# Queries and keys that pass through DRAM: one projection per batch, spread into their roles by transfers

## The chip, the cores and the metric

The kernel runs on one core of a Trainium2 chip. The metric is device time in microseconds. The engines are TensorE (PE in the profile; PEld is its loading of weights), VectorE (DVE), ScalarE (ACT), GpSimd (POOL) and SyncE (SP), whose queue issues most of the transfers.

## The reference, cut to what matters

```python
def _L0_attn_ref(x, W_Q, W_K, W_V, W_O):            # b, s, d = 32, 256, 128;  H = 16, HD = 8
    Q = (x @ W_Q.T).reshape(b, s, H, HD).transpose(0, 2, 1, 3)
    ...
    attn = jnp.einsum('bhqd,bhkd->bhqk', Q, K) / jnp.sqrt(jnp.float32(HD))
    bias = slopes[:, None, None] * rel[None, :, :]   # rel = min(k - q, 0)
    attn = jnp.where(causal[None, None], attn + bias[None], -jnp.inf)
    attn = jax.nn.softmax(attn, axis=-1)
    out = jnp.einsum('bhqk,bhkd->bhqd', attn, V)
    return out.transpose(0, 2, 1, 3).reshape(b, s, d) @ W_O.T
...
x = x + _L0_attn_ref(_layernorm(x), ...)
x = x + _L0_ffn_ref(_layernorm(x), ...)              # RMS norm, top 2 of 8 experts, silu(a) * b @ W2
```

Everything is float32. Attention has 32 batches of 256 positions, with 16 heads of 8 dimensions each; the feed-forward layer sends each of the 8192 rows to two of eight experts.

## The kernel before

**Part A** is attention with the routing, **part B** the experts and the sum of their results. The change touches part A, and of part B only the count of one semaphore.

Part A is one software pipeline over batches. `schedule` runs `iteration(i, h, even)` for i from FIRST to LAST with h = 0 and 1; a hardware loop over two batches does the middle. An iteration works on several batches at once: in half h of iteration i, TensorE makes the scores from which the row maxima of batch i+1 come (`scores_for_max`), and the scores of batch i that go through the exponential (`scores_for_exp`), for heads 8h to 8h+7. Each engine executes its instructions in the order in which they are written; semaphores join the engines.

Scores are made four heads at a time (a "chunk"). One operand is dense: 32 partitions for each of the four heads hold that head's dimensions in three copies (the high part of the split float32 value, its low part, and the high part again), and some constant rows that bring in the position bias and the maximum. The other operand is block-diagonal (`qm`, `km`): for head g only its 32 partitions are non-zero, so one matmul over 128 partitions gives 512 columns of scores of separate heads. A bf16 matmul with a causal pattern behind each (`ident_bf`, `causal`, L812, L817, L829, L835) adds the mask. Both kinds of scores have two banks of PSUM each, `s1` and `s2`; four more banks, `X[0]` to `X[3]`, hold everything else that TensorE makes.

The operands are made in this way, for each half of a batch and for queries and keys apart:

- `project` (L792 to L800): for each of two chunks a bf16 matmul with constants (L798) and a float32 matmul of 256 columns with weights that are repeated in three copies (L799), into `X[1]` (keys) or `X[2]` (queries).
- ScalarE rounds the bank to its high part, `hi` (L460, L484). VectorE subtracts that part in the rows that hold low parts (`stack`, L539), into `ks` or `qs`.
- VectorE copies `ks` into the diagonal blocks of `km`, four copies (`masked_keys`, L547); GpSimd does so with `qs` and `qm` (`masked_queries`, L372).

The maxima (L562) are split in two parts on VectorE, transposed on TensorE (L907), copied by ScalarE to `maxT` (L456), and go by four transfers of SyncE's queue into rows of `qm` (L328). ScalarE makes the exponentials (L472, L490) into `pk1` and `pk0`; `weigh_values` (L845, L848) multiplies them with the values, ScalarE copies the sum to `oT` (L465), TensorE transposes it (L974), VectorE divides (L580, L582), TensorE transposes once more (L927), ScalarE copies to `onT` (L476), TensorE multiplies with the output weights (L949), and VectorE adds the residual (`add_attention`, L589). Every second iteration takes four tiles of rows through the router (`scaled_rows`, `transpose_rows`, `router`, `pick_step`, `count_rows`, `places_of_rows`), and GpSimd sends them to the experts' regions in DRAM (L407).

Of the kernel before, what the change touches and what calls it, by code (L numbers as in the profile page):

```python
# [15 lines left out]
def build_program(nc, x_in, wq_in, wk_in, wv_in, wo_in, const_f32, const_bf16, ln_w_in, wg_in, bg_in, w1a_in, b1_in,  # L16
# [36 lines left out]
    with ctx:  # L53
# [8 lines left out]
        cf = sb("cf", [P, 3 + P], fp32)  # L62
        minus_half, lo_rows_q, lo_rows_k = cf[:, 0:1], cf[:, 1:2], cf[:, 2:3]
        ident = cf[:, 3:3 + P]
        mv_all = sb("mv_all", [P, TILES, 2], fp32)
        xs_dram = nc.dram_tensor("expert_inputs", [(E * REGION + EMPTY_TILES) * CHUNK, ROW], fp32, kind="Internal").ap()
        ys_dram = nc.dram_tensor("expert_outputs", [2 * TILES * P + (EMPTY_TILES + E) * CHUNK, D], fp32, kind="Internal").ap()
        w1 = sb("w1", [P, E, 2, F], fp32)
# [22 lines left out]
        with ExitStack() as part_a:  # L91
# [3 lines left out]
            wq = sba("wq", [P, NC, P], fp32)  # L95
            wk = sba("wk", [P, NC, P], fp32)
            wv = sba("wv", [P, D], fp32)
            wo = sba("wo", [P, D], fp32)
            cb = sba("cb", [P, P + 8 * P + S + 2 * NC * P], bf16)
# [3 lines left out]
            pos_rows = cb[:, 9 * P:9 * P + S]  # L103
            const_q = cb[:, 9 * P + S:9 * P + S + NC * P].rearrange("p (c m) -> p c m", c=NC)
            const_k = cb[:, 9 * P + S + NC * P:].rearrange("p (c m) -> p c m", c=NC)
# [7 lines left out]
            hi = sba("hi", [P, 2, 2, S], fp32r)  # L113
            qs = sba("qs", [P, NC, S], fp32r)
            ks = sba("ks", [P, 2, NC, S], fp32r)

            qm = [sba(f"qm{i}", [P, NC, NG, S], fp32r) for i in range(2)]
# [3 lines left out]
            parts = sba("parts", [P, NT, NG, 2, 2], fp32r)  # L121
            maxT = sba("maxT", [4 * NG, 2, S], fp32r)
            pk0 = sba("pk0", [P, 2, NG, S], fp32)
# [61 lines left out]
            s1 = part_a.enter_context(nc.psum_tensor("s1", [P, 2, 512], fp32))  # L185
            s2 = part_a.enter_context(nc.psum_tensor("s2", [P, 2, 512], fp32))


            X = [part_a.enter_context(nc.psum_tensor(f"x{i}", [P, 512], fp32)) for i in range(4)]


            x_loaded = sem("x_loaded")
            rest_loaded = sem("rest_loaded")
# [10 lines left out]
            km_ready = sem("km_ready")  # L204
            qm_ready = sem("qm_ready")
            v_ps = sem("v_ps")
            v_ready = sem("v_ready")
            hi_k = sem("hi_k")
            hi_q = sem("hi_q")
            proj_k = sem("proj_k")  # L210
            proj_q = sem("proj_q")
            stack_k = sem("stack_k")
            stack_q = sem("stack_q")
# [20 lines left out]
            FIRST, LAST = -2, NB + 4  # L234
# [3 lines left out]
            def schedule(eng, iteration):  # L238
# [8 lines left out]
                with eng.Fori(STEADY, NB - 4, 2) as i:  # L247
# [4 lines left out]
                for i in range(NB - 4, LAST):  # L252
                    step(i)
# [12 lines left out]
            last_rows = (as_rows(pk0[:, :, :, :].rearrange("p c g s -> p (c g s)")),  # L266
# [16 lines left out]
            def pair_of(i, h):  # L283

                return i + 1 + h, 1 - h, 2 * i + 3 + h
# [4 lines left out]
            def _(sp):  # L290
# [4 lines left out]
                load_x(0, 2, x_loaded)  # L295

                sp.dma_start(cf[:, :], const_f32).then_inc(w_loaded, 16)
                sp.dma_start(cb[:, :], const_bf16).then_inc(w_loaded, 16)
                sp.dma_start(wq[:, :, :], wq_in).then_inc(w_loaded, 16)
                sp.dma_start(wk[:, :, :], wk_in).then_inc(w_loaded, 16)  # L300
                sp.dma_start(wv[:, :], wv_in).then_inc(w_loaded, 16)
                sp.dma_start(wo[:, :], wo_in).then_inc(w_loaded, 16)

# [6 lines left out]
                load_x(2, NB - 2, rest_loaded)  # L310

                for ab, src in enumerate((w1a_in, w1b_in)):
# [474 lines left out]
            def _(pe):  # L787
# [89 lines left out]
                def values(i, par, even):  # L877

                    if not within(i + 1):
                        return  # L880
# [495 lines left out]
```

## Time and profile before

| | us |
|---|---|
| median of 3 runs (1239.42 to 1240.45) | 1240.3 |
| the profiled execution, its own time | 1238.6 |
| its span, first to last instruction | 1236.7 |
| TensorE busy | 1092.5 (88%) |
| VectorE busy | 928.1 (75%) |
| ScalarE busy | 558.2 (45%) |
| GpSimd busy | 528.3 (43%) |

A share of the span is a mean over stages. The table of slices tells them apart: one slice is 30.9 us, so the first 25 slices or so are part A and the rest is part B. Start and length of an instruction in a timeline are in microseconds; the ends of matmuls are modelled, so one matmul's length overlaps the next one's start, and the step from start to start is what counts.

### The profile page before, as it was taken

What the parts mean: (1) busy time and instruction counts of PE and PEld (TensorE: products, weight loads), DVE (VectorE), ACT (ScalarE), POOL (GpSimd) and SP (SyncE); (2) the same over time, 40 slices, a digit from 0 to 9 for tenths busy, and PEclk for the clock granted to TensorE, in tenths of its full rate; (3) what the DMA queues carried; (4) which work ended last, traced back from release to release, by engine and by line L of the source; (5) the groups of instructions that cost most, each with busy time, mean ns of one, the idle gap of its engine ahead of it and who ended that gap; (6) DMA issues with size and microseconds to landing.
All of it is one profiled execution on the core that took longest, in us unless ns stands there. A gap on an engine that the chain in (4) does not pass through costs nothing. (4 is left out here: it accounts for less than half of the span.)

```text
span 1236.7 us, 27399 instructions
## 1 busy us (share of the span) xinstructions
PE 1092.5 (88%) x7876; PEld 774.7 (63%) x7877; DVE 928.1 (75%) x2357; ACT 558.2 (45%) x1054; POOL 528.3 (43%) x724
## 2 busy tenths in 40 slices
PE   4899999999999999999999997169999999999940
PEld 2566655655655655655555654158888888888840
DVE  5888888989989989989889985346656565665628
ACT  1455544544544544544544543034444444444425
POOL 4223254454454454554554553504334433443330
PEclk9899999999999999999999998579999999999985
DMA  9100000000000000000000000241121112111129
GB/s 311 75 3 3 3 20 7 15 19 3 17 19 3 17 19 1 19 19 1 19 19 2 20 21 19 78 159 57 54 60 54 56 55 59 54 56 54 43 96 337
DMA packets 48888, 60.18 MB, mean 49 GB/s; under 512 B 7536, under 2 KB 37360, under 8 KB 48560
## 3 DMA queue, kind: packets, MB, share of 16 engines
q1 hardware_dynamic: 39760, 40.80, 10.5%
q0 software_dynamic: 9088, 18.89, 4.6%
q8 instruction: 20, 0.33, 0.1%
q14 instruction: 20, 0.16, 0.0%
HBM read 35.54 MB, written 27.12 MB: 51 GB/s over the span
## 5 line engine op out<-in xcount | busy, mean ns | idle before, releaser
L372 POOL TENSOR_SCALAR qm<-qs 32x512 fp32r<-32x512 f32 x256 | 160.7, 628 | 232.6 <-DVE qs L539 180.4
L1125 POOL DMA_INDIRECT expert_outputs<-ys,result_now x156 | 149.4, 958 | 246.3 <-DVE ys L1227 208.7
L562 DVE TENSOR_REDUCE negmax<-s 128x2 f32<-128x512 f32 (+1 forms) x384 | 245.2, 680 | 6.4 <-issue 2.9
L1262 PE MATMUL ab_ps<-xhl,w_now 128*128 128x512 f32 x936 | 236.1, 401 | 3.2 <-DVE w_now L1221 2.7
L1198 DVE SCALAR_TENSOR_TENSOR hT<-ab_ps,bias_now,sa 128x512 f32<-128x512 f32 x156 | 117.0, 750 | 105.3 <-ACT sa L1153 66.8
L1262 PEld LDWEIGHTS ab_ps<-xhl,w_now 128*128 128x128 f32 x936 | 171.4, 190 | 37.1 <-DVE w_now L1221 4.0
L1153 ACT ACTIVATE sa<-ab_ps,bias_now 128x512 f32<-128x512 f32 x156 | 107.6, 690 | 192.4 <-PE ab_ps L1262 189.2
L490 ACT ACTIVATE pk<-s 128x512 f32<-128x512 f32 x256 | 139.5, 599 | 42.3 <-PE s L835 42.2
L1283 PEld LDWEIGHTS y_psb<-w,hT 128*128 128x128 f32 x1248 | 145.2, 192 | 4.5 <-issue 1.4
L1283 PE MATMUL y_psb<-w,hT 128*128 x1248 | 145.7, 275 | 1.0 <-DVE hT L1198 1.0
L407 POOL DMA_INDIRECT expert_inputs<-xrows,slot_now x112 | 109.7, 980 | 45.8 <-issue 34.2
L547 DVE CAST km<-ks 32x512 fp32r<-32x512 f32 x256 | 117.3, 458 | 5.5 <-DVE slot_now L680 2.9
L832 PE MATMUL s<-qm,ks 128*128 128x512 f32 x256 | 116.3, 505 | 0.5 <-ACT pk L472 0.3
L815 PE MATMUL s<-km,qs 128*128 128x512 f32 x256 | 109.2, 485 | 0.6 <-DVE negmax L562 0.6
L456 ACT CAST maxT<-x 16x256 fp32r<-16x256 f32 x64 | 23.2, 362 | 175.1 <-PE x L907 175.1
L539 DVE SCALAR_TENSOR_TENSOR ks<-hi,cf,x 128x512 fp32r<-128x512 f32 x64 | 47.8, 747 | 46.7 <-ACT hi L460 46.7
L845 PE MATMUL x<-pk,va 128*32 128x256 f32 x1024 | 81.8, 391 | 0.0
L811 PE MATMUL s<-km,qs 128*128 128x512 f32 x128 | 63.5, 517 | 19.6 <-DVE negmax L562 17.0
L798 PE MATMUL x<-cb 128*128 128x256 bf16 x256 | 71.0, 277 | 8.3 <-issue 3.7
L799 PE MATMUL x<-xnT,wk 128*128 128x256 f32 x256 | 75.8, 392 | 0.0
L799 PE MATMUL x<-xnT,wq 128*128 128x256 f32 x256 | 74.0, 385 | 0.0
L817 PE MATMUL s<-cb 128*128 128x256 bf16 x256 | 72.7, 284 | 0.0
(146 smaller groups left out, 1923.7 us busy)
## 6 DMA issues: line engine op xcount, KB each, us to landing
xg<-expert_inputs SPq DMA_DIRECT2D x39, 264.0 KB, 2.8
yg<-expert_outputs SPq DMA_DIRECT2D x32, 256.0 KB, 4.1
w<-in_dram SPq DMA_DIRECT2D x3, 2048.0 KB, 14.3
qm<-maxT SPq DMA_DIRECT2D x256, 4.0 KB
out_dram<-xs SPq DMA_DIRECT2D x16, 256.0 KB, 4.1
xs<-in_dram SPq DMA_DIRECT2D x1, 3840.0 KB, 16.7
expert_outputs<-ys,result_now POOLq DMA_INDIRECT x156, 2.2
expert_inputs<-in_dram SPq DMA_DIRECT2D x8, 264.0 KB, 4.8
```

The lines of the kernel that those rows point to most:

```text
L372: last = nc.gpsimd.tensor_scalar(qm[buf][32 * head:32 * head + 32, 2 * h:2 * h + 2, head, :], qs[32 * head:32 * head + 32, 2 * h:2 * h + 2 ...
L407: nc.gpsimd.indirect_dma_start(xs_dram, bass.IndirectOffsetOnAxis(slots[:, choice, t:t + 1], 0), rows[:, t, choice, :], None).then_inc(sca ...
L490: nc.scalar.activation(pk0[:, u - 1, 2 * b:2 * b + 2, :].rearrange("p h q -> p (h q)"), s2[:, b, :], ACT.Exp).then_inc(exp_ready, 1)
L547: last = nc.vector.tensor_copy(km[32 * head:32 * head + 32, 2 * p:2 * p + 2, head, :], ks[32 * head:32 * head + 32, par, 2 * p:2 * p + 2, :])
L562: reduce(dst, src, AX.X, ALU.max, negate=True).then_inc(max_ready, 1)
L799: last = nc.tensor.matmul(dst, w[:, ch, :], xnT[:, par, :], start=False, stop=True)
L815: nc.tensor.matmul(s1[:, b, :], qs[:, c, P:S], km[:, c, 2 * b:2 * b + 2, :], start=True, stop=False)
L832: nc.tensor.matmul(s2[:, b, :], ks[:, par, c, 0:P], qm[par][:, c, 2 * b:2 * b + 2, :], start=True, stop=False)
L1125: nc.gpsimd.indirect_dma_start(ys_dram, bass.IndirectOffsetOnAxis(result_now[:, 1 - s, t:t + 1], 0), ys[:, 1 - s, t, :], None).then_inc(y_ ...
L1198: stt(hT[:, s, c, :], ab_ps[c % 2][1][:, :], bias_now[:, s, FC + c:FC + c + 1], sa[:, c % 2, :], ALU.add, ALU.mult).then_inc(h_ready, 1)
L1262: last_i = nc.tensor.matmul(ab_ps[c % 2][ab][:, :], w1_now[:, s, wpart, ab, c * P:(c + 1) * P], xhl[:, s, xpart, :], start=m == 0, stop=m ...
L1283: last_i = nc.tensor.matmul(y_psb[o][:, t * D:(t + 1) * D], hT[:, o, c, t * P:(t + 1) * P], w2[:, bass.ds(e[0] * F + c * D, D)], start=c = ...
```

## The change

**Projection.** `project` runs once per batch: two float32 matmuls of 256 columns (L823, L824), with weights whose columns are sorted by dimension first and head behind it (`by_dim`), each into half of `X[1]`. The constants' matmuls go. ScalarE rounds the bank once (`hi`, L530) and VectorE subtracts once (`lo`, `low_parts`, L581).

**Role image in DRAM.** For each parity of the batch there is a DRAM tensor `image` of six blocks of 32 rows of 4 KB: query low, query high twice, key high twice, key low. SyncE writes the two low blocks with one transfer of 256 KB (`write_roles`, L368), ScalarE's queue writes the high blocks with two (`write_high`, L498), right behind its copy L530. Reads, all from SyncE's queue: `read_dense` fills 96 partitions of `qd` or `kd` in one transfer (384 KB); `read_masked` fills the diagonal blocks of half of `km` or `qm` in four transfers of 48 KB. The constant rows (positions, ones) sit in partitions 96 to 127 and are loaded once at the start, through a copy in DRAM. A batch thus has 3 writes of 256 KB, 2 dense reads and 16 masked ones, and two transfers (L402) of the maxima in place of eight. `masked_keys`, `masked_queries` and `stack` are gone; `qm` has one buffer instead of two.

**Banks.** `s1` and `s2` become six banks `sc`, used in turn: the scores for the maximum u = 0, 1, 2 take pairs 0, 2, 1, those for the exponential take pairs 1, 0, 2. The mask is written first, and the scores are added to it. For everything else two banks are left: `X[1]` for projections, weighed values and the router, `X[0]` for the transpositions, values and output.

**Order.** The pipeline is one iteration longer at its front (FIRST = -3). Both calls of `weigh_values` of a half batch now stand at the start of the next half, around the scores for the maximum. `x`, the experts' weights and the empty rows are loaded piece by piece in the first iterations (`load_more`).

```diff
-                def project(q, par, p):
-                    w, const = ((wk, const_k), (wq, const_q))[q]
-                    for c in range(2):
-                        ch = 2 * p + c
-                        dst = X[1 + q][:, c * S:(c + 1) * S]
-                        nc.tensor.matmul(dst, const[:, ch, :], pos_rows, start=True, stop=False)
-                        last = nc.tensor.matmul(dst, w[:, ch, :], xnT[:, par, :], start=False, stop=True)
-                    last.then_inc(proj_q if q else proj_k, 1)
+                def project(par):
+                    nc.tensor.matmul(X[1][:, 0:S], wq[:, :], xnT[:, par, :], start=True, stop=True)
+                    nc.tensor.matmul(X[1][:, S:2 * S], wk[:, :], xnT[:, par, :], start=True, stop=True).then_inc(proj_ps, 1)
...
+                def write_high(n, par):
+                    wait(act, qd_placed, 16 * (n - 1))
+                    wait(act, kd_placed, 16 * (n - 1))
+                    act.sem_inc(turn_w, 1)
+                    for p in range(2):
+                        wait(act, km_placed[p], 64 * (n - 1))
+                        wait(act, qm_placed[p], 64 * (n - 1))
+                        act.sem_inc(turn_w, 1)
+                    act.wait_ge(hi_ready, n + 1)
+                    for w in range(2):
+                        act.dma_start(blocks(par, 1 + 2 * w, 3 + 2 * w, 1),
+                                      hi[:, w, :].bitcast(fp32).unsqueeze(1).to_broadcast([P, 2, S])).then_inc(image_written, 16)
...
+                def low_parts(n):
+                    dve.wait_ge(hi_ready, n + 1)
+                    wait(dve, image_written, 48 * n)
+                    tt(lo[:, :, :], X[1][:, :].rearrange("p (w s) -> p w s", w=2), hi[:, :, :].bitcast(fp32),
+                       ALU.subtract).then_inc(lo_ready, 1)
...
+                    if h == 0 and within(i + 1):
+                        sp.wait_ge(image_written, 48 * (i + 2))
+                        wait(sp, s1_ps, 12 * i + 12)
+                        read_masked(km, 3, 1 - par, 1, km_placed[1])
...
+                    if h == 0 and within(i):
+                        wait(sp, s2_ps, 12 * i)
+                        read_masked(qm, 0, par, 1, qm_placed[1])
+                    if h == 0 and within(i + 1):
+                        read_dense(kd, 3, 1 - par, kd_placed)
+                    if h == 1 and within(i + 2):
+                        sp.wait_ge(image_written, 48 * (i + 3))
+                        wait(sp, s1_ps, 12 * i + 18)
+                        read_masked(km, 3, par, 0, km_placed[0])
+                        read_dense(qd, 0, par, qd_placed)
...
+            def bank1(u, b):
+                return sc[:, 2 * (0, 2, 1)[u] + b, :]
+            def bank2(u, b):
+                return sc[:, 2 * (1, 0, 2)[u] + b, :]
```

Where this moves work is seen in the order of the instructions. TensorE, first half of an even iteration in the loop, before (`s` are the score banks, L799 the projections):

```order
L845 MATMUL x<-pk,va 32x256 x4
L848 MATMUL x<-pk,va 32x128 x4
...
L811 MATMUL s<-km,qs 128x512
L812 MATMUL s<-cb 128x512
...
L798 MATMUL x<-cb 128x256
L799 MATMUL x<-xnT,wk 128x256
L798 MATMUL x<-cb 128x256
L799 MATMUL x<-xnT,wk 128x256
...
L949 MATMUL x<-wo,onT 128x128 x2
```

The same stretch of the changed kernel, from the first weighed values to the end of the half (L861 are scores, L829 and L832 masks, L991 the output product, L1024 the transposition of `oT`):

```order
L871 MATMUL x<-pk,va 32x256 x4
L874 MATMUL x<-pk,va 32x128 x4
...
L861 MATMUL sc<-km,qd 128x512 x2
L871 MATMUL x<-pk,va 32x256 x4
L874 MATMUL x<-pk,va 32x128 x4
...
L823 MATMUL x<-xnT,wq 128x256
L824 MATMUL x<-xnT,wk 128x256
...
L991 MATMUL x<-wo,onT 128x128 x2
...
L861 MATMUL sc<-qm,kd 128x512 x2
L1024 MATMUL x<-cf,oT 128x128 x4
```

Sixteen matmuls of 256 columns per batch have become two, both groups of weighed values stand at the front, and L1024 stands at the end of the half, behind L991, in the same bank `X[0]`.

ScalarE, the same half of the changed kernel (L516 copies the weighed values, L530 the projections; before, L476 came right behind the first two exponentials L472):

```order
L516 COPY oT<-x 128x512
...
L526 CAST maxT<-x 16x256
...
L530 CAST hi<-x 128x512
...
L498 DMA roles<-hi 128x2x256 x2
...
L510 ACTIVATE pk<-sc 128x512
...
L510 ACTIVATE pk<-sc 128x512
...
L540 COPY onT<-x 128x256
```

Between the first two exponentials and the copy L540 now stand L526, L530, the two transfers and two more exponentials; TensorE's L991 reads what L540 writes.

## Rows read from the trace of the kernel before

**Rows 1.** Page, part 2: TensorE's busy tenths and the transfer rate, in 40 slices.
```profile
PE   4899999999999999999999997169999999999940
...
GB/s 311 75 3 3 3 20 7 15 19 3 17 19 3 17 19 1 19 19 1 19 19 2 20 21 19 78 159 57 54 60 54 56 55 59 54 56 54 43 96 337
```
**Rows 2.** Window of the loop: span, busy (count) by engine, clock, DMA share, GB/s.
```profile
400.00:500.00 100.00, 95.14 (x729) 58.69 (x729) 88.67 (x246) 49.38 (x103) 50.69 (x75) 1.00 0.05 15
```
**Rows 3.** Timeline, TensorE, over two batches: start, length, work, idle before.
```profile
399.83 0.50 PE L811 MATMUL s<-km,qs 128*128 128x512 f32 x1
...
423.84 0.50 PE L811 MATMUL s<-km,qs 128*128 128x512 f32 x1
...
424.87 0.38 PE L907 MATMUL x<-cf,parts 128*16 128x128 f32 x2
...
427.50 0.48 PE L815 MATMUL s<-km,qs 128*128 128x512 f32 x1
...
428.31 0.27 PE L798 MATMUL x<-cb 128*128 128x256 bf16 x1
...
428.85 0.27 PE L798 MATMUL x<-cb 128*128 128x256 bf16 x1
...
432.08 0.64 PE L845 MATMUL x<-pk,va 128*32 128x256 f32 x8
...
432.87 0.66 PE L974 MATMUL x<-cf,oT 128*128 128x128 f32 x4
433.37 0.38 PE L981 MATMUL x<-cf,xn 128*128 128x128 f32 x2
...
435.12 0.51 PE L811 MATMUL s<-km,qs 128*128 128x512 f32 x1 [0.58 <-DVE negmax L562]
...
446.60 0.50 PE L811 MATMUL s<-km,qs 128*128 128x512 f32 x1
```
**Rows 4.** Groups by form: the constants' matmuls (count, busy, mean ns, idle before).
```profile
L798 PE MATMUL x<-cb 128*128 128x256 bf16 x256 | 71.0, 277 | 8.3 <-issue 3.7 <-DVE on L582 1.3 <-ACT xnT L499 0.5
```
**Rows 5.** Groups by form: copies and subtractions removed; last, one maximum of scores.
```profile
L547 DVE CAST km<-ks 32x512 fp32r<-32x512 f32 x256 | 117.3, 458 | 5.5 <-DVE slot_now L680 2.9
L539 DVE SCALAR_TENSOR_TENSOR ks<-hi,cf,x 128x512 fp32r<-128x512 f32 x64 | 47.8, 747 | 46.7 <-ACT hi L460 46.7
L460 ACT CAST hi<-x 128x512 fp32r<-128x512 f32 x64 | 37.5, 587 | 69.0 <-PE x L799 69.0
...
L562 DVE TENSOR_REDUCE negmax<-s 128x2 f32<-128x512 f32 x256 | 162.9, 678 | 1.0 <-PE s L817 0.9
```
**Rows 6.** Timeline, ScalarE, in a half batch of the loop.
```profile
403.95 1.10 ACT L472 ACTIVATE pk<-s 128x512 f32<-128x512 f32 x2
404.92 0.40 ACT L476 COPY onT<-x 128x256 f32<-128x256 f32 x1
```
**Rows 7.** Timeline, SyncE's queue at the start.
```profile
0.71 0.44 SPq L292 DMA_DIRECT2D xs<-in_dram  x1
1.20 0.46 SPq L297 DMA_DIRECT2D cf<-in_dram  x1
```
**Rows 8.** Page, part 6: KB of one transfer, us to landing.
```profile
out_dram<-xs SPq DMA_DIRECT2D x16, 256.0 KB, 4.1
expert_inputs<-in_dram SPq DMA_DIRECT2D x8, 264.0 KB, 4.8
```
**Rows 9.** Timeline, TensorE: its first matmul and two long waits.
```profile
11.92 0.66 PE L981 MATMUL x<-cf,xn 128*128 128x128 f32 x2 [11.92 <-DVE xn L524]
...
29.51 0.47 PE L811 MATMUL s<-km,qs 128*128 128x512 f32 x1 [2.25 <-DVE negmax L562]
...
38.98 0.77 PE L811 MATMUL s<-km,qs 128*128 128x512 f32 x1 [2.46 <-DVE negmax L562]
```
**Rows 10.** Window behind the second of these waits; columns as in rows 2.
```profile
43.00:45.00 2.00, 2.00 (x7) 0.96 (x5) 0.71 (x2) 1.04 (x2) 0.00 (x0) 0.50 0.03 6
```
**Rows 11.** Timeline, TensorE: the first transposition of part B.
```profile
811.05 1.12 PE L1272 MATMUL xt_ps<-cf,xg 128*128 128x128 f32 x4 [23.76 <-DMA xg<-expert_inputs]
```

More of the change, by code:

```diff
@@ new lines, in masks_for_exp, with scores @@
+                def masks_for_exp(i, h, u):
+                    freed = (6 * (2 * i + h + 1) + 5, 6 * (2 * i + h + 2) + 1, 6 * (2 * i + h + 2) + 3)[u]
+                    for b in range(2):
+                        pe.wait_ge(max_ready, cap(freed + b, 6 * HALVES))
+                        if isinstance(i, int):
+                            wait(pe, exp_ready, 6 * (2 * i + h - 1) + 2 * u + 1 + b)
+                        mask(bank2(u, b), causalT, u, 0)
+                def scores(bank_of, dense, masked, par, p, u, done):
+                    for b in range(2):
+                        block = slice(0, P) if (u == 0) == (dense is qd) else slice(P, S)
@@ L916, in iteration @@
-                    if within(i):
-                        scores_for_exp(i, g_e, h, par, 0)
+                    for_max(1)
+                    if h == 0 and within(i + 2):
+                        wait(pe, oT_ready, 2 * i)
+                        if ends:
+                            wait(pe, lo_ready, i + 2)
+                        pe.wait_ge(xnT_ready, i + 3)
+                        project(par)
+                    if h == 1 and sends_at(i, even):
+                        pe.wait_ge(oT_ready, cap(2 * i + 1, HALVES))
+                        count_rows(i)
@@ L935, in iteration @@
[L935 to L945 removed]
+                    for_max(2)
                     if h == 0 and within(i - 2):
@@ L948, in iteration @@
                         for t in range(NT):
-                            last = nc.tensor.matmul(X[3][:, S + t * D:S + (t + 1) * D], onT[:, t * P:(t + 1) * P], wo[:, :],
+                            last = nc.tensor.matmul(X[0][:, S + t * D:S + (t + 1) * D], onT[:, t * P:(t + 1) * P], wo[:, :],
                                                     start=True, stop=True)
                         last.then_inc(y_ps, 1)
-                    if h == 1 and not even:
-                        values(i, par, even)
@@ L1339, in layout_constants, with by_dim @@
                    + TILES * q[:, None, None]).astype(np.uint32)
-    return f32, b16, route, route16, empty.view(np.float32), result_rows
-def wide(w, np):
-    out = np.zeros((128, 4, 4, 32), w.dtype)
-    wt = w.T.reshape(128, 4, 4, 8)
-    for copy in range(3):
-        out[:, :, :, 4 + 8 * copy:12 + 8 * copy] = wt
-    return out.reshape(128, 4, 128)
+    return f32, b16, rows, route, route16, empty.view(np.float32), result_rows
+def by_dim(w):
+    return w.T.reshape(128, 4, 4, 8).transpose(0, 3, 2, 1).reshape(128, 128)
 def kernel(L0_attn_x, L0_attn_W_Q, L0_attn_W_K, L0_attn_W_V, L0_attn_W_O, L0_ffn_ln_w, L0_ffn_Wg, L0_ffn_bg, L0_ffn_W1a,
```

597 lines of the change are left out of this document (291 added, 306 removed).

## The prediction, on record before the changed kernel was seen on the chip

> **What bounds the kernel now.** I read the table of slices first: TensorE is busy nine tenths in nearly every slice of part A and of part B, with a dip between them, and the transfers carry a few GB/s in part A behind the start [rows 1]. A window inside the loop is sharper: TensorE 95.1 of 100 us at the full clock, VectorE 88.7, ScalarE 49, the transfer engines 0.05 [rows 2]. So TensorE sets the pace and VectorE follows closely. The timeline gives the period: the first score matmul of a pair of batches starts at 399.83, that of the next pair at 446.60 [rows 3], so **a batch takes 23.4 us**; the waits in between are short, such as the 0.58 us before 435.12. Part B, from the transposition at 811.05 on [rows 11], has the same instructions after the change; I keep its 425.7 us to the end of the span, and the drain of part A before it.
>
> **TensorE's work.** L798 counts 256, 8 per batch, and behind each stands a float32 matmul of 256 columns [rows 4]. From one such pair to the next is 0.54 us (428.31 to 428.85), of which the float32 matmul, four passes to the constants' one, is 0.43 [rows 3]. Eight pairs are 4.3 us per batch; the two float32 matmuls that replace them are 0.9. **TensorE loses 3.4 us per batch.** The scores stay, 12 matmuls of 512 columns and 12 masks per half. Two of them with full masks took 1.03 us (423.84 to 424.87), two with half masks 0.81 (427.50 to 428.31) [rows 3]; two groups of the first and four of the second kind are 5.3 us per half. I take the order with the masks first at the same price.
>
> **The other engines.** VectorE loses 8 copies of 458 ns and 4 subtractions of 747 ns and gains one of these: 3.66 + 2.99 - 0.75 = 5.9 us per batch. ScalarE loses three casts of 587 ns and gains two issues of transfers [rows 5]. GpSimd loses its eight masked copies. None of these is the bound by its sum, so they pay only through waits.
>
> TensorE's sum is not the result either: with two banks in place of four outside the scores, and another order on ScalarE, new waits appear. I laid the halves out in order, with the rows' durations: one `weigh_values` 0.79 (432.08 to 432.87), transposition of the maxima 0.35, of `oT` 0.5 (432.87 to 433.37) [rows 3], two exponentials 1.1, a half bank's copy 0.4 [rows 6], a full bank's 0.59, two maxima 1.3 (678 ns each, overlapping) [rows 5].
> *First half, even.* TensorE ends the first exponential scores at 3.6 us, the projection at 5.6. ScalarE: `oT` until 3.4, exponentials until 4.7, `maxT` until 5.1, `hi` from 5.8 to 6.4, then two issues. No row shows an issue on ScalarE's queue. The nearest is SyncE's, 0.44 us long and 0.49 from one to the next [rows 7]. Bounds: nothing (it runs beside the exponentials), and 1.0 us each, twice SyncE's price. I take 0.5, since it is the same form of transfer. ScalarE is then free at 7.45, its exponentials end at 8.55, and `onT` at 8.9. TensorE reaches the output product at 7.4, so **it waits 1.6 us for `onT`**. It ends the last scores at 10.1, transposes `oT`, and the next half's `weigh_values` waits for the last exponential at 11.1. This half takes 11.1 us.
> *Second half, even.* The values wait for `maxT` until 5.15 (0.4 us), the router's rows for VectorE's `scaled_rows` until 7.3 (0.25); router and transposition end at 10.5.
> *First half, odd.* VectorE has the twelve small steps of the router's choice in it. Its `add_attention` starts at 10.4 only; the transposition of `oT` goes to the bank that this reads, so it starts at 10.85, and the half takes 11.5.
> *Second half, odd.* 9.2, set by the last exponential.
> The four make 42.3 for two batches: **21.2 us per batch against 23.4**. With an issue of nothing it is 20.7 (the odd half is set by VectorE in any case), with 1.0 us each 22.0. Over 31 batches (the first is thin) 2.2 x 31 = 68 us are saved; the bounds are 84 and 43.
>
> **The transfers, and what hides them.** A batch moves 3 x 256 + 2 x 384 + 16 x 48 KB = 2.3 MB where it moved 32 KB. At the 311 GB/s of the first slice [rows 1] that is 7.6 us of 21.2. SyncE issues 21 transfers, 21 x 0.49 = 10.3 us of its queue [rows 7]. The chain with a deadline goes from the projection (5.6 in the first half) to the first scores for the maximum two halves later (21.2 + 0.8): 16.4 us. In it: `hi` 0.6; issues 1.0; the writes, of which 256 KB land after 4.1 us [rows 8] and the other two need 1.7 more at 311 GB/s; five issues 2.4; the last read, 384 KB, 3.6 by the same row. Sum 13.3, so 3.1 us of slack. I cost the round trip at nothing in the loop; beyond that slack each microsecond comes once per batch. The cover is the second half's scores.
>
> Only a page prices small pieces: the Trainium skill, "DMA: Bandwidth & Descriptors", section Bandwidth, says that transfers under 64 KB are dominated by their descriptors and gives 0.95 us for one of 64 KB. By it 16 masked reads are an estimated 15 us per batch, and the transfer engines nearly as full as TensorE. It bears on the second rival below; the first slice's 311 GB/s was with larger pieces mostly.
>
> **Start.** Before, the first matmul is at 11.92 [rows 9]. Now TensorE also waits for the constant rows: eight issues until 4.5 us, a copy of 1.3 MB inside DRAM (264 KB land after 4.8 us [rows 8]; 1 MB more at half of 311 GB/s, since it is read and written in DRAM, gives some 11, of which the first loads hide none), six transfers with 1.5 MB, some 7 us, and six small ones behind them: about 26 us, 14 later. Then the first round trip of 13 us stands open where the removed steps took about half. The thin halves are shorter in return. I take 15 us for all (bounds 8 and 25), and 6 more where the 1.8 MB of empty rows go in front of one iteration's reads (bounds 0 and 10): 21 us.
>
> **Sum.** 1238.6 - 68 + 21 = 1191.6 against the profiled time, and 1193 against the median, which is 1.7 higher.
>
> **Rivals.**
> *Fewer waits.* TensorE's work alone is 2 x 5.3 for scores, 4 x 0.79 for weighed values, and about 5 for the rest, 18.8 us per batch. If half of my waits are not there (19.9 per batch), the time is 1193 - 1.3 x 31 = 1153. For it speak VectorE's and ScalarE's reserves; against it the order on ScalarE.
> *The round trip binds.* If it takes 4.4 us more than my 13.3, a batch grows by 1.3 us: 1193 + 40 = 1233. For it speaks that 16 of the reads are small, against it that such a lengthening is a third of the chain.
> *The clock falls* (the other side). TensorE waited 2.46 us before 38.98, and behind that the granted clock stood at 0.50, which is 1.2 GHz, until 45 [rows 9, 10]: 5.8 us for work of 2.9. Behind 2.25 us of waiting at 29.51 the same work went at full speed [rows 9]. My longest wait is 1.6 us. From about 2.4 us on, which is an issue of 0.9 us on ScalarE instead of 0.5, I expect each batch to pay 2.9: 1193 + 31 x 2.9 = 1283. The Trainium skill, "TensorE: Matmul & The Clock Gate", section "HAM oscillation — how this bites in real kernels", tells of a kernel that fell back to the low clock at every tile, for a wait of this kind; the stretch at 0.50 agrees.
> *Nothing gained.* Loop and start cancel only if a batch costs 22.7.
>
> **How the numbers follow.** Forecast 1193, chance 0.55, its own range 1165 (20.7 per batch, start at 8) to 1232 (22.0, start at 25 and 10). Fewer waits 0.13, round trip 0.14, clock 0.10, further slower cases (a much longer round trip) 0.05, nothing gained 0.03. The range 1150 to 1240 leaves out the clock, those further cases and the edges, about 0.2. Less than 0.2% can't be told from no change here. Faster: 0.55 + 0.13 + 0.14 = 0.82; same 0.03; slower 0.15.
>
> **What would show it.** In the loop TensorE's busy share falls from 95 to about 88 and VectorE's from 89 to some 72, at clock 1.00; the DMA share rises to about 0.4. Two batches take 42.3 us. L991 waits some 1.6 us for ScalarE's L540; L1024 waits in odd iterations for VectorE's L621. What would prove me wrong: L861 waiting in the loop for `km_placed` or `qd_placed`, ScalarE's queue held longer than 1.0 us at L498, a clock under 1.00, or the first scores for the exponential later than about 58 us.

## The result, and where the time went

The changed kernel takes **1228.5 us** (median of 4 runs, 1224.6 to 1231.1) against 1240.4 (1239.4 to 1241.5) before: ratio 0.990, 95% interval 0.987 to 0.993. The forecast was 1193, with a range of 1150 to 1240. So the sign and the range held, but the gain is 12 us where 47 were forecast. The profiled execution took 1224.6 us, the shortest of the four, and its span is 1222.7.

To place the difference, I use one mark that both kernels have: the transposition of the maxima of a batch (L907 before, L959 after). Batches 0, 8 and 31, TensorE's timeline, before and changed:

```profile
30.98 0.39 PE L907 MATMUL x<-cf,parts 128*16 128x128 f32 x2 [0.24 <-DVE parts L571]
...
202.71 0.38 PE L907 MATMUL x<-cf,parts 128*16 128x128 f32 x2
...
737.81 0.38 PE L907 MATMUL x<-cf,parts 128*16 128x128 f32 x2
```

```profile
44.88 0.39 PE L959 MATMUL x<-cf,parts 128*16 128x128 f32 x2 [1.41 <-DVE parts L603]
...
229.94 0.38 PE L959 MATMUL x<-cf,parts 128*16 128x128 f32 x2
...
722.76 0.38 PE L959 MATMUL x<-cf,parts 128*16 128x128 f32 x2
```

| stretch, us | before | after | difference | forecast |
|---|---|---|---|---|
| start, to the mark of batch 0 | 31.0 | 44.9 | +13.9 | +15 |
| batches 0 to 8 | 171.7 | 185.1 | +13.3 | -17.6 + 6 |
| batches 8 to 31 | 535.1 | 492.8 | -42.3 | -50.6 |
| drain of part A | 73.2 | 74.8 | +1.5 | 0 |
| part B | 425.6 | 425.2 | -0.5 | 0 |

The first eight batches, forecast 12 us shorter, are 13 longer: that is 25 of the 33 us by which the profiled spans miss the forecast. The other 8 are missing in the loop, where a batch takes 21.4 us and not 21.2, and took 23.3 before and not 23.4. What fills both? The window inside the loop that answers to [rows 2], columns as there:

```profile
400.00:500.00 100.00, 86.71 (x734) 56.57 (x737) 68.41 (x218) 46.87 (x97) 32.71 (x51) 0.97 0.38 120
```

TensorE and VectorE are where the forecast had them (88 and 72), the transfer engines too (0.4). But the clock is 0.97, and over the first eight batches 0.92. The page's slices show where it is lowest in part A, 7 and 8 tenths in slices 2 to 4, which hold the first batches:

```profile
PE   1567878888888888888878785189999999999940
...
PEclk9788999999999999989999997589999999999985
DMA  6554464343434334343443420342111121111129
```

The waits of TensorE between 229.94 and 722.76 us (columns: engine, what and line, releaser, us in total, times, longest):

```profile
PE x L991 <- ACT onT L540: 51.8, 23, 4.0
PE x L871 <- ACT pk L510: 12.5, 27, 0.9
PE sc L829 <- issue: 7.8, 46, 0.3
```

The wait that I forecast at 1.6 us a batch is there, at the place forecast, with 51.8 / 23 = 2.25. ScalarE's timeline around it, in two first halves of the loop:

```profile
413.80 0.59 ACT L530 CAST hi<-x 128x512 fp32r<-128x512 f32 x1 [0.78 <-PE x L824]
415.69 1.00 ACTq L498 DMA_DIRECT2D roles<-hi  x2
416.80 1.08 ACT L510 ACTIVATE pk<-sc 128x512 f32<-128x512 f32 x2 [2.42 <-issue]
417.77 0.38 ACT L540 COPY onT<-x 128x256 f32<-128x256 f32 x1
...
436.10 0.59 ACT L530 CAST hi<-x 128x512 fp32r<-128x512 f32 x1 [0.94 <-PE x L824]
437.19 1.19 ACTq L498 DMA_DIRECT2D roles<-hi  x2
438.50 1.08 ACT L510 ACTIVATE pk<-sc 128x512 f32<-128x512 f32 x2 [1.81 <-issue]
```

The two issues take 1.0 us together, as forecast. But ScalarE is free at 414.39 and issues the first only at 415.69: it is **held for 1.3 us ahead of its issue**, on average 0.7 in the loop and 1.9 in the first eight batches. It waits there (in `write_high`) until all reads of the batch whose image it overwrites have landed. Why are they so late? SyncE's queue over one batch:

```profile
416.31 0.40 SPq L368 DMA_DIRECT2D roles<-lo  x1
420.61 3.23 SPq L353 DMA_DIRECT2D km<-roles  x4
423.88 0.50 SPq L346 DMA_DIRECT2D qd<-roles  x1
424.57 3.19 SPq L353 DMA_DIRECT2D qm<-roles  x4
428.12 0.67 SPq L402 DMA_DIRECT2D qm<-maxT  x1
429.07 3.20 SPq L353 DMA_DIRECT2D km<-roles  x4
432.39 3.17 SPq L353 DMA_DIRECT2D qm<-roles  x4
435.60 0.50 SPq L346 DMA_DIRECT2D kd<-roles  x1
436.46 0.67 SPq L402 DMA_DIRECT2D qm<-maxT  x1
437.82 0.40 SPq L368 DMA_DIRECT2D roles<-lo  x1
```

Two things are to be seen. A masked read costs this queue **0.8 us to issue** (3.23 for four), not the 0.49 of [rows 7]; a dense one is 0.50. And the queue is never at rest: 15.5 us of issues, 3.9 in which it waits for the image to land (416.71 to 420.61), and 2.1 in eight small gaps make the 21.5 us from one L368 to the next. This is a **circle**: the next image may be written only when the last read of the old one has landed; the first read of the new one waits, in the same queue, until the write has landed. In this batch the circle's length is the batch's length. Between the marks of batches 8 and 31 SyncE waits 66.8 us for the image to land (22 times) and 10.4 for all other reasons, of which 5.8 (8 times) for VectorE's low parts `lo`: in those turns the engines' own work was part of the circle.

### The profile page after: what moved, and what is told of

The parts are those of the page before. It is cut to its first block and busy times, and to the rows that moved or that the text cites. A ratio compares the mean times of both kernels' runs of the same rounds, so it can differ in the third digit from the quotient of the medians.

```text
span 1222.7 us, 26122 instructions
## 1 busy us (share of the span) xinstructions
PE 972.6 (80%) x7172; PEld 722.0 (59%) x7237; DVE 732.3 (60%) x2005; ACT 510.7 (42%) x958; POOL 357.5 (29%) x467
## 5 line engine op out<-in xcount | busy, mean ns | idle before, releaser
L595 DVE TENSOR_REDUCE negmax<-sc 128x2 f32<-128x512 f32 (+1 forms) x384 | 247.0, 685 | 158.8 <-PE sc L861 154.0
L510 ACT ACTIVATE pk<-sc 128x512 f32<-128x512 f32 x384 | 208.3, 596 | 130.3 <-PE sc L861 61.2
L861 PE MATMUL sc<-km,qd 128*128 128x512 f32 x384 | 146.3, 463 | 16.1 <-DMA qd<-roles 16.1
L861 PE MATMUL sc<-qm,kd 128*128 128x512 f32 x384 | 148.6, 469 | 0.9 <-DMA qm<-maxT 0.9
L516 ACT COPY oT<-x 128x512 f32<-128x512 f32 x64 | 37.6, 587 | 193.6 <-PE x L874 193.6
L832 PE MATMUL sc<-cb 128*128 128x256 bf16 x512 | 100.8, 279 | 0.0
L991 PE MATMUL x<-wo,onT 128*128 128x128 f32 x128 | 25.1, 323 | 72.5 <-ACT onT L540 72.5
L861 PEld LDWEIGHTS sc<-km,qd 128*128 128x128 f32 x384 | 64.6, 196 | 28.8 <-issue 18.8
L829 PE MATMUL sc<-cb 128*128 128x512 bf16 x192 | 65.0, 394 | 10.6 <-issue 10.6
L861 PEld LDWEIGHTS sc<-qm,kd 128*128 128x128 f32 x384 | 65.5, 198 | 12.5 <-DMA qm<-roles 1.3
L991 PEld LDWEIGHTS x<-wo,onT 128*128 128x128 f32 x128 | 18.2, 206 | 86.0 <-ACT onT L540 86.0
```

The source lines that it names most:

```text
L510: nc.scalar.activation(out.rearrange("p g q -> p (g q)"), bank2(u, b), ACT.Exp).then_inc(exp_ready, 1)
L595: reduce(dst, src, AX.X, ALU.max, negate=True).then_inc(max_ready, 1)
L829: nc.tensor.matmul(bank, ident_bf, pattern, start=True, stop=False, skip_group_check=True)
L832: nc.tensor.matmul(diag, ident_bf, pattern[:, 0:2 * P], start=True, stop=False, skip_group_check=True)
L861: nc.tensor.matmul(bank_of(u, b), dense[:, par, 2 * p + (b if u == 0 else u - 1), block], moving, start=False, stop=True, skip_group_check ...
```

## The experiments

Two theories stood at first: **C**, that the circle through SyncE's queue sets the pace, and **W**, that only ScalarE's being held costs time, by what it makes TensorE wait. All kernels have a median of 4 runs, and a ratio to the kernel before in the same series of runs. The third column is the stretch between the marks of batches 0 and 8, the fourth one batch between 8 and 31, from the profile.

| | us | ratio to before (95%) | batches 0 to 8 | per batch, 8 to 31 |
|---|---|---|---|---|
| before | 1240 | | 171.7 | 23.3 |
| changed | 1228.5 | 0.990 (0.987 to 0.993) | 185.1 | 21.43 |
| 1: four more issues | 1288.7 | 1.039 (1.037 to 1.041) | 204.1 | 23.17 |
| 2: queries first | 1211.5 | 0.977 (0.975 to 0.979) | 176.9 | 21.10 |
| 3: keys from GpSimd | 1181.7 | 0.952 (0.950 to 0.954) | 164.8 | 20.42 |
| 4: weights later | 1223.6 | 0.987 (0.985 to 0.988) | 178.5 | 21.71 |
| 5: 3, and high parts later | 1168.1 | 0.941 (0.940 to 0.943) | 161.8 | 19.97 |
| 6: high parts later, alone | 1228.0 | 0.990 (0.987 to 0.993) | 184.2 | 21.39 |
| 7: 3 and 4 | 1180.4 | 0.952 (0.950 to 0.955) | 162.2 | 20.40 |
| 8: before, no constants' matmuls | 1231.8 | 0.993 (0.991 to 0.994) | 168.0 | 23.11 |
| 9: before, fewer copies | 1196.5 | 0.966 (0.964 to 0.968) | 163.4 | 21.72 |
| 10: before, 8 and 9 | 1189.7 | 0.960 (0.958 to 0.961) | 160.4 | 21.64 |
| 11: 5, start reordered | 1158.5 | 0.935 (0.934 to 0.937) | 160.8 | 19.79 |

**1. Four more issues in SyncE's queue.** Tiny transfers, which move next to nothing.

```diff
                         read_masked(km, 3, par, 0, km_placed[0])
+                        wait(sp, spare_read, 64 * (i + 2))
+                        sp.sem_inc(turn_s, 1)
+                        for m in range(4):
+                            sp.dma_start(spare[:, m, :], spare_dram).then_inc(spare_read, 16)
                         read_dense(qd, 0, par, qd_placed)
```

> The changed kernel with four more small reads (16 x 32 bytes each, from DRAM, used by nobody) on SyncE's queue in the second half of every iteration, ahead of the dense read of the queries. Theory C, the circle of transfers sets the pace (image landed, 16 masked reads and 5 others issued one behind the other by SyncE at 0.8 and 0.5 us, low parts written, landed): each batch grows by 4 x 0.45 = 1.8 us, 32 x 1.8 = 58 us, to about 1286. Theory W, only ScalarE's wait ahead of its own writes costs, and SyncE's queue has room: under 10 us more, 1229 to 1238.

The four take 1.75 us of the queue per batch:

```profile
436.99 1.75 SPq L397 DMA_DIRECT2D spare<-in_dram  x4
438.79 0.42 SPq L349 DMA_DIRECT2D qd<-roles  x1
```

A batch of the loop grew by 23.17 - 21.43 = 1.74 us. Nothing of the queue's time is hidden there: theory C. That the two agree to a hundredth is luck, since the changed kernel's single batches from 8 to 30 take anything from 20.1 to 23.2 us; in the first eight batches the growth is 2.4 us each. The whole grew by 60 us, where 58 were expected.

**2. Queries first.** `read_masked(qm, 0, par, 1, ...)`, the last reads of the image that is to be overwritten, stands ahead of the second half's keys in the queue; no issue is added or taken away.

```diff
+                    if h == 0 and within(i):
+                        wait(sp, s2_ps, 12 * i)
+                        sp.sem_inc(turn_s, 1)
+                        read_masked(qm, 0, par, 1, qm_placed[1])
                     if h == 0 and within(i + 1):
...
                         read_masked(km, 3, 1 - par, 1, km_placed[1])
-                    if h == 0 and within(i):
-                        wait(sp, s2_ps, 12 * i)
-                        sp.sem_inc(turn_s, 1)
-                        read_masked(qm, 0, par, 1, qm_placed[1])
```

> The changed kernel with two groups of reads swapped in SyncE's queue, in the first half of an iteration: the four masked reads of qm ahead of the four of km. ScalarE's write of the high parts waits for those of qm, which then land 3.2 us earlier; SyncE's queue issues the same 21 transfers per batch. Theory W (ScalarE's wait of 0.8 us per batch in the loop and 2 to 3.6 in the first batches is the cost): the wait goes, 0.8 x 24 + 2.5 x 6 = 34 us less, about 1195. Theory C (the circle through SyncE's queue): the wait ahead of L498 goes all the same, but the batch stays at 21.4 us and the time within 5 us of 1228.

17 us came back, between the two theories' numbers: neither had it. ScalarE is held 0.4 us instead of 0.7 in the loop, 0.8 instead of 1.9 at first, and what holds it now are the keys' reads:

```profile
404.28 0.90 ACTq L498 DMA_DIRECT2D roles<-hi  x2
405.29 1.08 ACT L510 ACTIVATE pk<-sc 128x512 f32<-128x512 f32 x2 [1.79 <-DMA km<-roles]
```

So where in the queue the last needed read stands counts as well as how long the queue is.

**3. The second half's masked keys from GpSimd's queue.** Same bytes, same number of transfers; SyncE's part of the circle is four issues (3.2 us) shorter (the removed lines are SyncE's, the added ones GpSimd's).

```diff
-                    if h == 0 and within(i + 1):
-                        sp.wait_ge(image_written, 48 * (i + 2))
...
-                        wait(sp, s1_ps, 12 * i + 12)
...
-                        read_masked(km, 3, 1 - par, 1, km_placed[1])
...
+                    if h == 0 and within(i + 1):
...
+                        pool.wait_ge(image_written, 48 * (i + 2))
...
+                        wait(pool, s1_ps, 12 * i + 12)
...
+                        for g in range(NG):
+                            pool.dma_start(km[g:ROLES:NG, 2:4, g, :].bitcast(fp32),
+                                           rows[g:ROLES:NG, 2:4, :]).then_inc(km_placed[1], 16)
```

> The changed kernel with the four masked reads of km of the first half issued from GpSimd's queue instead of SyncE's. SyncE then has 17 issues per batch, 3.2 us less. Theory C: the circle falls to 18.2 us and no longer binds; the batch falls to what ScalarE and TensorE give, 20.6 by my own layout less what the wait for the reads cost, time 1195 to 1205. Theory W: ScalarE's reads land earlier here too, 34 us less, about 1195. If both are wrong and the bound is TensorE with its matmuls alone, nothing changes (1228).

47 us came back with this one edit, more than either theory had; 20.2 of them in the first eight batches and 23.3 in the loop. ScalarE is held 0.03 us. What was forecast for the changed kernel is seen here: the wait at the output product at 1.5 us (forecast 1.6), the clock at 1.00, and the halves, by their first masks (a window of the loop, then TensorE's timeline):

```profile
400.00:500.00 100.00, 87.57 (x754) 56.90 (x763) 71.95 (x238) 48.18 (x100) 38.58 (x60) 1.00 0.43 130
```

```profile
401.59 0.38 PE L834 MATMUL sc<-cb 128*128 128x512 bf16 x1 [0.16 <-issue]
409.31 0.71 PE L996 MATMUL x<-wo,onT 128*128 128x128 f32 x4 [1.55 <-ACT onT L545]
...
412.67 0.38 PE L834 MATMUL sc<-cb 128*128 128x512 bf16 x1 [0.16 <-issue]
...
421.45 0.38 PE L834 MATMUL sc<-cb 128*128 128x512 bf16 x1 [0.16 <-issue]
...
432.36 0.38 PE L834 MATMUL sc<-cb 128*128 128x512 bf16 x1 [0.16 <-issue]
...
442.21 0.38 PE L834 MATMUL sc<-cb 128*128 128x512 bf16 x1 [0.16 <-issue]
```

The odd halves take 11.1 and 8.8 us, the even ones 10.9 and 9.85; the layout had 11.5 and 9.2, 11.1 and 10.5. Over the whole loop the changed kernel differs from this one in its first halves alone (means of 12.4 against 10.9 us in even iterations, 11.8 against 11.1 in odd ones); its second halves are as short. These are the halves in which ScalarE is held. GpSimd's plain issues cost 0.6 us each (2.48 for four), beside its sends of rows:

```profile
427.18 2.48 POOL L467 DMA_DIRECT2D km<-roles  x4 [0.33 <-issue]
```

**4. The experts' weights, biases and empty rows 28 iterations later**, in the changed kernel (`0 <= i - 26 < E` for `0 <= i + 2 < E`, and `i == 32` for `i == 4`).

> The changed kernel with the loads of the experts' weights (512 KB in each of eight iterations), of b1 and of the empty rows moved from the first iterations to the last eight. In the first eight batches it took 13 us longer than the kernel before, where I had expected it to gain. If the loads that share the engines and SyncE's queue with the reads do that: 10 to 15 us less, about 1215. If the circle of masked reads alone does it, 0 to 3 us less, since the loads are two issues of some 0.45 us in each.

5 us between the medians, which is less than the changed kernel's own four runs lie apart (6.5). In the profiled executions 6.6 us came back in the first eight batches and 6.6 were given back from there to batch 31, 4.3 of them before the first of the moved loads is issued. So the first eight batches fit the forecast's 6 us for these loads, and the gain in all is not shown.

**5 and 6. ScalarE's two writes behind its copy `onT`,** on top of experiment 3 and alone. The edit moves one call:

```diff
                         nc.scalar.copy(hi[:, :, :].rearrange("p w s -> p (w s)"), X[1][:, :]).then_inc(hi_ready, 1)
-                        write_high(i + 2, par)
...
                                        X[0][:, 0:S].rearrange("d (p t) -> d t p", t=NT)).then_inc(onT_ready, 1)
+                    if h == 0 and within(i + 2):
+                        write_high(i + 2, par)
```

> Edit: the third experiment (second half's masked keys read from GpSimd's queue) and, on top of it, ScalarE issues the two writes of high parts behind its copy onT instead of right behind its copy hi. The third experiment took 1181.7 us; its TensorE still waits 1.55 us per batch at the output product for onT. Theory that this wait is made by ScalarE's order, and that the round trip through DRAM now has slack: the two issues (about 1.0 us) leave the stretch ahead of onT, the wait falls to some 0.6; even first halves become 0.9 shorter, the odd ones not, since VectorE sets them: 0.45 us per batch, 14 us in all, 1168 us (1155 to 1180). Rival, that the round trip has no slack even now: the image is complete some 2.5 us later, and its readers with it: TensorE waits at the first scores for the maximum, 1 us or more per batch, 1210 us or more.

> Edit: the changed kernel, with ScalarE's two writes of high parts issued behind its copy onT instead of behind its copy hi; SyncE's queue is as in the changed kernel. Theory of the circle (image landed, 21 issues of SyncE's queue, next image may be written): the last of the three writes is now the high one, some 1.5 us behind the low one, and the circle is longer by that: about 22.5 us per batch instead of 21.4, 1228 + 33 = 1260 us (1240 to 1270), although ScalarE holds nothing ahead of onT any more. Rival theory, that what costs time in the changed kernel is only ScalarE's being held between hi and onT (0.7 us in the loop, 1.9 in the first eight batches, and 1.0 of issue): that goes, and the time falls to about 1185 us.

With the queue relieved, the edit brings 13.6 us, where 14 were expected. The even first halves are 1.15 us shorter (0.9 expected) and the even second ones 0.6 longer. In the odd first halves, 0.3 us shorter, TensorE now waits 1.1 us at the transposition of `oT` for VectorE's addition, as the forecast had it there. Alone it brings nothing: neither of the two numbers expected. TensorE's waits in experiment 6 (batches 8 to 31) tell why:

```profile
PE x L872 <- ACT pk L510: 38.2, 30, 3.9
PE x L1025 <- DVE xs L622: 14.8, 23, 1.2
PE x L992 <- ACT onT L539: 9.2, 23, 0.4
```

The wait for `onT` fell from 51.8 to 9.2 us, and the one for the exponentials that now stand behind the held issue rose from 12.5 to 38.2: **the wait moved, the batch stayed at 21.4 us**. That the batch did not get longer either has its reason in the queue: ScalarE now issues at 420.26, SyncE the low part at 420.40. Both wait for the same last read, so the later place in ScalarE's order is not later in time. I had priced the delay from the order instead of from the wait. Moving the wait brings nothing as long as the circle is as long as it was; W as the only cause is out.

**7. Experiments 3 and 4 together.**

> Edit: the third experiment (second half's masked keys read from GpSimd's queue, 1181.7 us) and the experts' weights, biases and empty rows loaded 28 iterations later. In the changed kernel the later loads were worth 5 us. Theory that they cost in the first iterations only because they lengthen SyncE's part of the circle, which the third experiment has relieved: nothing, 1181 us (1178 to 1184). Rival, that they cost by their transfers' own traffic (1.8 MB of empty rows ahead of a batch's reads): 5 us again, 1177 us.

1180.4 against 1181.7, with intervals that overlap: next to nothing, as expected if the loads cost only by lengthening a full queue. As experiment 4's 5 us are themselves not clear of the spread, this is consistent with that theory and doesn't show it.

**8 to 10. What bounded the kernel before.** 8 leaves out the constants' matmuls (L798), 9 three of the four heads' copies into `km` (L547: `range(1)` for `range(NG)`), 10 both.

```diff
-                        nc.tensor.matmul(dst, const[:, ch, :], pos_rows, start=True, stop=False)
-                        last = nc.tensor.matmul(dst, w[:, ch, :], xnT[:, par, :], start=False, stop=True)
+                        last = nc.tensor.matmul(dst, w[:, ch, :], xnT[:, par, :], start=True, stop=True)
```

> Edit: the kernel before, with the eight bf16 matmuls of constants per batch left out (no position bias and no maximum in the scores; all else as it was). TensorE loses 8 x 0.277 = 2.2 us of its 23.4 per batch. If TensorE's work alone sets the pace before, as my prediction has it, the time falls by 32 x 2.2 = 71 us to 1169 (1165 to 1185). If VectorE, busy 89 of 100 us, is already the next bound, it falls by 20 to 40 us only, 1200 to 1220.

This expectation was badly made: it took the 0.277 us of an L798 row as its cost, though that length overlaps the next matmul, and the step in [rows 3] is 0.11. By the step, 0.9 us per batch were to come back, 28 us. Even so only 8.6 did, 0.16 us per batch in the loop.

> Edit: the kernel before, with six of VectorE's eight copies into the diagonal blocks of km per batch left out (heads 1 to 3 of each chunk; the maxima are then those of one head in four). VectorE loses 6 x 0.458 = 2.7 us per batch, TensorE nothing. Leaving out eight constants' matmuls moved the kernel before by only 9 us. Theory now: in the kernel before VectorE's chain holds TensorE back as much as TensorE's own work does, so either alone pays little; VectorE's 2.7 us alone bring 10 to 25 us, 1215 to 1230. If VectorE alone were the bound, 31 x 2.7 = 84 us, 1156. If TensorE alone were it, nothing, 1239.

> Edit: the kernel before, with both left out: the eight constants' matmuls of TensorE and six of VectorE's eight copies per batch. Alone the first brought 9 us. If the two engines bind together, both brings more than the sum of the two alone: TensorE's 8 x 0.11 = 0.9 us per batch (the step from the constants' matmul to the next is 0.54, of which 0.43 is the float32 one) is then free to show, 28 us and what VectorE's waits cost before, 1195 to 1205 us. If the matmuls' time was hidden for another reason, it is the sum, some 9 us under the run with fewer copies.

9 brought 42.6 us, half of the copies' 84, more than the theory had. 10 brought 49.5, about the sum of the two (51). So a microsecond of VectorE's counted for more in the kernel before than one of TensorE's, although TensorE's busy share is 95% in the window. That share holds hidden waiting: from the mark of batch 8 to that of batch 31, experiment 9 has TensorE busy 492.4 us where it was 508.0 before, with the same matmuls at the same clock of 1.00, and its idle time fell from 27.1 to 7.1. In experiment 8 the waits took up part of the freed time, 32 us in seven kinds where the same seven had 24.5 before; the largest two:

```profile
PE s L810 <- DVE negmax L562: 13.0, 28, 0.7
PE x L887 <- DVEq L676: 5.9, 11, 0.5
```

What holds 9 and 10 at 21.7 us per batch stays open.

**11. The start in another order**, on top of experiment 5: the router's six small transfers ahead of the constant rows' copy, and TensorE's wait for the rows ahead of its first scores.

```diff
                 sp.dma_start(cb[:, :], const_bf16).then_inc(w_loaded, 16)
+                sp.dma_start(rc[:, :], route_f32).then_inc(wb_loaded, 16)
...
+                sp.dma_start(bg[:, :], bg_in.rearrange("(a e) -> a e", a=1).to_broadcast([P, E])).then_inc(wb_loaded, 16)
                 sp.dma_start(rows_dram, const_rows).then_inc(rows_copied, 16)
```

> Edit: the fifth experiment (1168.1 us) with another order at the start: the router's six small transfers are issued ahead of the constant rows' copy in DRAM instead of behind it and its wait, and TensorE waits for the constant rows ahead of its first scores instead of ahead of its first projection. In the fifth experiment VectorE waits 17 us for the last of these transfers, until 24.09, although the first batch's statistics are there at 6; the first projection runs at 26 and the first scores at 40.6. Theory: the first projection then runs at 9 to 11, and the first round trip lies beside the constant rows' 16 us: first scores at about 29, 12 us earlier, 1156 us (1153 to 1160). Rival: the first round trip's transfers wait behind the constant rows' 3 MB, and only 3 to 6 us come back, 1163 us.

9.6 us came back, 6.9 of them at the mark of batch 0 (47.4 to 40.6), where theory had 12 and the rival 3 to 6: between the two. The time is in the theory's range, but in part because the loop was shorter too (19.79 against 19.97 us per batch), which this edit doesn't explain. In the changed kernel VectorE stands for 14 us at its start (the rows below), with `xn` behind it. In experiment 11 the first projection came 15 us before experiment 5's, but the image's reads wait for it until 26.05, since the first low part, issued at 17.44, has landed only by then, behind the constant rows (24.03) and `x` (25.22). VectorE in the changed kernel:

```profile
7.45 0.23 DVE L721 TENSOR_SCALAR wq<-wq 128x128 f32<-128x128 f32 x1 [1.54 <-DMA cb<-in_dram]
21.89 0.23 DVE L723 TENSOR_SCALAR wg<-wg,ln_w 128x8 f32<-128x8 f32 x1 [14.22 <-DMA bg<-in_dram]
```

SyncE's queue in experiment 11:

```profile
17.44 0.38 SPq L368 DMA_DIRECT2D roles<-lo  x1
17.88 0.52 SPq L304 DMA_DIRECT2D xs<-in_dram  x1
26.05 3.37 SPq L353 DMA_DIRECT2D km<-roles  x4
```

This is the fastest version, 1158.5 us (1156.4 to 1159.7), 70 us under the changed kernel and 81 under the one before.

## Why the prediction was right and wrong

**The layout of the halves (a fair size, long by 4%).** Forecast 42.3 us for two batches; the changed kernel takes 43.6 (L829 from 400.49 to 444.12), and without the circle, in experiment 3, 40.6. So 21.2 per batch was a fair size of what the engines need. One part did not come: L1024 was to wait for VectorE in odd iterations, and waits 0.2 us in the whole loop, since the longer wait at L991 ahead of it covers this one; it shows only in experiments 5 and 6 (14.2 and 14.8 us).

**TensorE and VectorE (effect right, reading wrong).** Busy shares 87 and 68 against 88 and 72. But "TensorE sets the pace" is not what experiments 8 to 10 show: VectorE's steps came back at half their length and TensorE's at a fifth in the loop, and the modelled busy share hid it. The layout did not need that sentence, since it laid out both.

**ScalarE's issues (right, and not enough).** 0.5 us each, as taken: 1.0 and 1.19 for two. The bounds (0 to 1.0) were about the issue; what ScalarE waits for ahead of it, in the first lines of `write_high`, had no price in the sum at all.

**The round trip, at nothing in the loop (the step that failed).** Two errors in it. The term "21 x 0.49 = 10.3 us of its queue" is 15.5 us, since 16 of the 21 are issued at 0.8 us and not at the 0.49 of a plain load. And the chain that I priced had a beginning (the projection) and an end (the first scores), 13.3 us of 16.4 (its parts add up to 13.4); it left out that SyncE's queue runs in order and that the images are two, so that the write waits for the previous reads: the chain bites its own tail. With the queue's numbers the circle is 15.5 + 3.9 + 2.1 = 21.5 us, just over what the halves need, where the forecast had a queue half empty. Of the rivals "the round trip binds" was the one that came (1233 there, 1228 here), with a chance of 0.14 and a place, the scores waiting for reads, at which nothing waits in the loop. That its 1233 is near is luck: it was worked out from a chain 4.4 us longer than laid out, not from a full queue. TensorE's waits show at `onT`, two engines further. Two signs of being wrong that the prediction named did come, ScalarE held for over 1.0 us at L498 (1.3 in the batch shown) and a clock under 1.00. The price that I gave, each microsecond beyond the slack once per batch, is what experiment 1 shows.

**The clock (a rival that came in part, its condition wrong).** Forecast: falls from a wait of about 2.4 us on, through a longer stay on ScalarE. Behind a wait of 2.94 us at 418.20 the clock stayed at full; behind one of 2.33 us at 439.90 it fell, and what follows is drawn out (TensorE's timeline, and the window behind each):

```profile
418.20 0.71 PE L991 MATMUL x<-wo,onT 128*128 128x128 f32 x4 [2.94 <-ACT onT L540]
...
439.90 0.71 PE L991 MATMUL x<-wo,onT 128*128 128x128 f32 x4 [2.33 <-ACT onT L540]
...
440.58 0.89 PE L861 MATMUL sc<-qm,kd 128*128 128x512 f32 x2
...
442.28 1.08 PE L871 MATMUL x<-pk,va 128*32 128x256 f32 x8
```

```profile
418.20:422.20 4.00, 3.50 (x31) 2.27 (x32) 1.16 (x5) 1.09 (x2) 1.06 (x2) 1.00 0.51 180
440.60:444.20 3.60, 3.27 (x27) 1.78 (x25) 1.51 (x7) 1.09 (x2) 0.00 (x0) 0.55 0.10 29
```

The granted clock is 0.55 behind the second, most of it at 1.2 GHz. So the length of the one wait does not tell here whether the clock falls. The section "HAM oscillation — how this bites in real kernels" of the page that the prediction cites from the Trainium skill, "TensorE: Matmul & The Clock Gate", has the fall at every tile; here it comes in some batches only: the loop's mean is 0.97, not the lasting fall that the rival at 1283 had. The size of the loss can be read roughly: from the mark of batch 0 to that of batch 31 TensorE is busy 559 us in the changed kernel and 543 in experiment 3, with the same instructions. The two stretches differ by 43.5 us, so the waits themselves are the larger part. That the 16 us are the low clock is an estimate and not shown, since TensorE's modelled busy time differed by as much between the kernel before and experiment 9 at the same clock.

**The first eight batches (sign wrong).** Forecast -17.6 + 6, measured +13.3. ScalarE was held there for 1.9 us per batch, at a clock of 0.92, while the loads of `x` and of the weights stood in the same full queue. Experiment 3 alone brings them to 164.8 us (-6.9), so 20.2 of the missing 24.9 us are the same circle. The rest is a term of the sum: 2.2 us per batch were taken off a batch of 23.4 us, but the kernel before takes 21.5 on average here (19.3 to 21.4 in each of the first five), so there was less to save. How much of the 20.2 is the longer landing of the image under those loads stays open.

**Start (right in sum).** +13.9 against +15; the first matmul came at 22.8 instead of 26. Bounds of 8 and 25 were wide enough. That 6.9 us of it hung on an order of issues (experiment 11) I had not seen.

**Small transfers' price.** By the Trainium skill, "DMA: Bandwidth & Descriptors", section Bandwidth, I had estimated 15 us of transfer per batch for the masked reads and engines nearly as full as TensorE. The DMA share is 0.38, 8.1 us of 21.4 by the measured window, near the 7.6 that the rate gave; and experiment 3 is 47 us faster with the same bytes in the same pieces. The pieces of 48 KB cost here at their issue more than in the engines.

## What to carry to other kernels

When data go through memory and back with a few buffers, write down the whole circle: write issued, landed, every issue of the queue that reads it, last read landed, next write. Its sum against the period of the engines tells whether it is hidden; a chain from producer to consumer alone does not. Price each issue by the shape of its transfer, and if a circle is just under the bound, look first for another engine's queue. The engine on which the wait appears (here TensorE at `onT`) may be two steps from the one that makes it, and moving that wait changed nothing (experiment 6) until the circle was relieved (experiment 5).

## What the runs showed of the hardware that I had not expected

- An issue on SyncE's queue costs by its shape: 0.38 to 0.50 us for tiles and dense reads, 0.67 for the maxima, 0.80 for a masked read (24 partitions of 2 x 256 values); on GpSimd's queue a masked read took 0.6.
- A bf16 matmul of 256 columns counts 0.277 us as busy and stands for 0.11 in the steps; eight of them taken out of a batch returned 0.16 us, not 0.9.
- Behind a wait of 2.33 us of TensorE (439.90) the granted clock was 0.55 for some 3.6 us; behind one of 2.94 us in the same loop (418.20) it stayed at 1.00, as it had before behind 2.25 us [rows 9].
- TensorE's modelled busy time holds hidden waiting: 508.0 and 492.4 us for the same matmuls at the same clock (before and experiment 9).
